# Row maxima of the first attention copied into PSUM by ScalarE for three of nine key tiles, in place of a matmul

## The chip, the cores and the metric

One core of one Trainium2 chip. The metric is device time in microseconds of one execution of the whole program; the times given are of three executions of the kernel before.

## What is computed

The reference is a chain of four residual blocks on x of shape (2, 1024, 256): a cross attention, a mixture of experts, a second narrow attention and a quantized gated feed-forward. The change touches only the first:

```python
xn = layer_norm(x, g1, b1); ln_lat = layer_norm(latents, g2, b2)
q = ln_lat @ Wq                                   # latents: layernorm of x, 2 x 1024 rows
kv = jnp.concatenate([xn, ln_lat], axis=1) @ Wkv  # xn from the context: 77 rows
weight = jnp.einsum('bhld,bhnd->bhln', q * scale, k * scale)
weight = jnp.where(full_mask[:, None, None, :], weight, neg)
weight = jax.nn.softmax(weight.astype(jnp.float32), axis=-1)
out = jnp.einsum('bhln,bhnd->bhld', weight, v)
return out.transpose(0, 2, 1, 3).reshape(b, l, heads * dim_head) @ Wout
```

There are 16 heads of 64, 1024 queries and 1101 keys for each of the two batches, all in fp32 accuracy. The softmax subtracts the largest score of a query before the exponential.

## The kernel before

`attention_phase` (L455) works on 8 pairs of heads, one pair per turn of a loop, and within a pair on 4 units j: two batches by two blocks of 512 queries. That gives 32 units. A unit holds 9 key tiles t = 0 to 8, eight of 128 keys and one of 77. The two heads of a pair lie on the lower and upper 64 partitions, so each product is a pair of matmuls, one per head.

Scores of a tile (`scores`, L834) stand with keys on the partitions and queries along the free dimension, in one of two PSUM buffers `sc` of two banks each, taken in turn. They are a sum of four terms: three products of high and low halves of k and q (each operand is split in two fp32r parts), and a fourth, all-ones weights `onesr` times `qm`, a tile that is zero but for one row per head with the negated maxima of the queries. The fourth term therefore adds the negated maximum of its query to every score. ScalarE then takes one Exp over 1024 columns (L655), and for tile 8 one with the mask as bias (L657). GpSimd adds the results up for the denominator (L602, L607), and PE multiplies them with v (`values`, L846).

The maxima of a unit are found one unit ahead. PE computes the scores a second time, queries on the partitions, from the high halves alone ("max", L801, and "cmax", L806, in three PSUM banks `side`); VectorE reduces each bank (L711, L714) and joins them to `negmax` (L719); PE transposes this ("turn", L811); VectorE copies it to `maxrow` (L725), 8 partitions of 128 values, four for each head; and SyncE moves it with two transfers (L553) into the rows of `qm` for the next unit. `qm` and the other per-unit tiles exist twice.

The order of all this is written out by hand in `unit_order`: every engine walks through the same list and passes the jobs of others by. In it "s" is a tile of scores, "v" one of values, "m" a max job, and "k" and "q" are projections for later units, whose results ScalarE copies (L631) and VectorE completes (L747). "k" jobs stand only in units 0 and 2. "sum" and "inv" (L824) are the denominator and its transposition, "out" the output product (L830, L737).

```python
first = [s[0], *m[0:2], s[1], *m[2:4], s[2], *m[4:6], *k[0], s[3], *m[6:8], s[4], *m[8:10], ("sum", 0), *v[0:4]]
second = [("inv", 0), s[5], *m[10:12], s[6], *m[12:14], *k[1], s[7], *m[14:16], *v[4:7]]
third = [("cmax", 0), ("cmax", 1), s[8], ("turn", 0), *out[0:2], *k[2], ("q", (j + 2) % UNITS), *out[2:4], *v[7:9]]
```

A tile t of scores waits on PE until Exp t-2 has freed its buffer (`exp_done`, which starts at 2). A pair of max jobs waits for two free banks, that is for VectorE's reductions of earlier jobs (`side_done`). Before tile 0 PE waits for the two transfers into `qm` (`row_in`). SyncE also loads v for the next pair of heads from device memory (L546, L547, packets of 512 bytes) after the units with odd j.

Of the kernel before, what the change touches and what calls it, by code (L numbers as in the profile page):

```python
# [6 lines left out]
ACT = mybir.ActivationFunctionType  # L7
# [11 lines left out]
P = 128  # L19
# [7 lines left out]
TB = 512  # L27
# [30 lines left out]
def f32(ap):  # L58

    return ap.bitcast(F32)  # L60
# [83 lines left out]
NKT = S // P + 1  # L144
# [286 lines left out]
UNITS = 4  # L431
# [5 lines left out]

SIDE = ("max", "cmax", "q", "k", "turn", "sum", "inv", "out")  # L440
PAIRED = ("max", "cmax", "out")

# [12 lines left out]
def attention_phase(nc, wraw, wrest, par_in, wout, mask, mask_cols, yh, yl, ctx_h, ctx_l, v_dram, x, ident):  # L455
    orders = [unit_order(j) for j in range(UNITS)]
    plan = [[job for job in order if job[0] in SIDE] for order in orders]
    flat = [job for unit in plan for job in unit]
    JOBS = len(flat)
# [4 lines left out]
    PRO = len(prologue)  # L464

    sum_at = [first_job[j] + plan[j].index(("sum", 0)) for j in range(UNITS)]
    last_out = [max(first_job[j] + n for n, (kind, _) in enumerate(plan[j]) if kind == "out") for j in range(UNITS)]
    SPLITS = sum(kind in "qk" for kind, _ in flat)  # L470
    PRO_SPLITS = sum(kind in "qk" for kind, _ in prologue)
# [8 lines left out]
    with ExitStack() as stack:  # L480
        al = Alloc(nc, stack, "att")
# [16 lines left out]
        o_sum = al.sb("o_sum", [P, 2 * P])  # L498
        ones = al.sb("ones", [P, QUARTER])
        onesr = al.sb("onesr", [P, P], F32R)  # L500
        mx = al.sb("mx", [P, 8, 3])
        negmax = al.sb("negmax", [P, 8])
        maxrow = al.sb("maxrow", [8, P], F32R)
# [5 lines left out]
        sc = [al.ps(f"sc{i}", [P, 2, TB]) for i in range(2)]  # L509
# [14 lines left out]
        high_done = al.sem("high_done")  # L524
        negmax_done = al.sem("negmax_done")
        row_in = al.sem("row_in")
        sc_ready = al.sem("sc_ready")
        exp_done = al.sem("exp_done")
        pv_done = al.sem("pv_done")
# [9 lines left out]
        @block.sync  # L539
        def _(sp):  # L540
            sp.dma_start(keep_u[:, :, :], mask.unsqueeze(0).to_broadcast([P, B, C])).then_inc(mask_in, 16)
            sp.dma_start(mcol_u[0:C, :], mask_cols).then_inc(mask_in, 16)

            def load_values(b, pair):
                rows = v_dram[b * (NKT - 1):(b + 1) * (NKT - 1), :, ds(pair * P, P)]
                sp.dma_start(v[b][:, 0:NKT - 1, :], rows.rearrange("t p n -> p t n")).then_inc(v_in[b], 16)  # L546
                sp.dma_start(v[b][0:C, NKT - 1, :], v_dram[NT + b, 0:C, ds(pair * P, P)]).then_inc(v_in[b], 16)  # L547

            def row_of_maxima(n, slot):

                sp.wait_ge(side_done, n + 1)
                for h in range(2):
                    sp.dma_start(f32(qm[slot][h * DH:h * DH + 1, :]).rearrange("o (t p) -> o t p", p=P),  # L553
                                 f32(maxrow[4 * h:4 * h + 4, :])).then_inc(row_in, 16)

            load_values(0, 0)
            load_values(1, 0)
            sp.dma_start(wo[:, :, :], wout.rearrange("(n p) d -> p n d", p=P)).then_inc(wo_in, 16)
            sp.wait_ge(qm_zero, 2)
            row_of_maxima(PRO - 2, 0)  # L560

            def pair(p, last):
                n = 0
                for j in range(UNITS):
                    for kind, i in plan[j]:
                        if kind == "turn":
                            row_of_maxima(p * JOBS + (PRO + n), (j + 1) % 2)
                        n += 1
                    if j % 2 and not last:

                        sp.wait_ge(pv_done, (p * UNITS + j + 1) * NKT + PSLOTS)
                        load_values(j // 2, p + 1)

            with sp.Fori(0, PAIRS - 1) as p:
                pair(p, False)
            pair(PAIRS - 1, True)
            sp.wait_ge(row_in, (PAIRS * UNITS + 1) * 32)

# [31 lines left out]
        @block.scalar  # L610
        def _(act):

            act.sem_inc(exp_done, 2)
            act.sem_inc(o_copied, 1)
            act.wait_ge(par_in, 16 * 4)

            def weights(p):


                for dst, src in ((wh, wraw), (wl, f32(wrest[:, :, :, :]))):  # L620
                    for s in range(2):
                        last = nc.scalar.activation(dst[:, :, s, :], src[:, :, s, ds(p * P, P)], ACT.Copy,  # L622
                                                    scale=0.125 if s == 0 else 1.0)
                last.then_inc(wh_done, 1)

            def high(kind, i, n, bank, kslot):

                act.wait_ge(side_ready, n + 1)
                w = CP if (kind, i) == ("k", 2) else TB
                dst = qh[i % 2][:, :] if kind == "q" else kh[kslot][:, i * TB:i * TB + w]  # L630
                nc.scalar.activation(dst, side[bank][:, 0:w], ACT.Copy).then_inc(high_done, 1)  # L631

            weights(0)
            for n in pro_splits:
                high(*prologue[n], n, n % SIDE_BANKS, 0)
            act.wait_ge(init_pool, 1)
            act.wait_ge(wo_in, 16)
            act.wait_ge(init_dve, 2)

            with act.Fori(0, PAIRS) as p:  # L640
                for j in range(UNITS):
                    u = p * UNITS + j
                    n = first_job[j]

                    def exponentials(t):
                        g = u * NKT + t
                        rows = P if t < NKT - 1 else C
                        act.wait_ge(sc_ready, g + 1)

                        act.wait_ge(pv_done, g + 1)  # L650
                        act.wait_ge(acc_done, g + 1)
                        src = sc[(j * NKT + t) % 2][0:rows, :, :]
                        dst = probs[(j * NKT + t) % PSLOTS][0:rows, :, :]
                        if t < NKT - 1:
                            nc.scalar.activation(dst, src, ACT.Exp).then_inc(exp_done, 1)  # L655
                        else:
                            nc.scalar.activation(dst, src, ACT.Exp, bias=mcol[0:C, j // 2:j // 2 + 1]).then_inc(exp_done, 1)  # L657

                    for kind, i in orders[j]:
                        if kind == "s":  # L660
                            exponentials(i)
                            if j == 1 and i == 1:

                                act.wait_ge(side_ready, p * JOBS + (PRO + last_out[0] + 1))
                                nc.scalar.activation(wop[:, :].unsqueeze(1), wo[:, ds(p, 1), :], ACT.Copy).then_inc(wop_done, 1)
                            if j == 2 and i == 1:
                                act.wait_ge(side_done, p * JOBS + (PRO + first_job[2]))
                                weights(p + 1)
                        elif kind in "qk":
                            high(kind, i, p * JOBS + (PRO + n), n % SIDE_BANKS, (j // 2 + 1) % 2)  # L670
                        n += kind in SIDE

                    act.wait_ge(pv_done, u * NKT + (NKT + PSLOTS))

                    act.wait_ge(side_ready, p * JOBS + (PRO + last_out[j] + 1))
                    nc.scalar.activation(o_raw[:, :], po[:, :], ACT.Copy).then_inc(o_copied, 1)

        @block.vector
        def _(dve):
# [74 lines left out]
            with dve.Fori(0, PAIRS) as p:  # L754
                n = h = 0
                for j in range(UNITS):
                    u = p * UNITS + j
                    was = (j - 1) % UNITS
                    for kind, i in orders[j]:
                        if kind not in SIDE:  # L760
                            continue
# [15 lines left out]
        def _(pe):  # L777
# [56 lines left out]
            def scores(j, t):  # L834
                rows = P if t < NKT - 1 else CP - 1
                dst = sc[(j * NKT + t) % 2]
                k_h, k_l, q_h, q_l, q_m = kh[j // 2], kl[j // 2], qh[j % 2], ql[j % 2], qm[j % 2]
                keys = slice(t * P, t * P + rows)
                terms = ((k_h, keys, q_h), (k_h, keys, q_l), (k_l, keys, q_h), (onesr, slice(0, rows), q_m))
                for m, (kk, cols, qq) in enumerate(terms):  # L840
                    for h in range(2):
                        last = pe.matmul(dst[0:rows, h, :], kk[rows_of[h], cols], qq[rows_of[h], :],  # L842
                                         start=(m == 0), stop=(m == 3))
                last.then_inc(sc_ready, 1)

            def values(j, t):  # L846
# [21 lines left out]
            with pe.Fori(0, PAIRS) as p:  # L868
                n = 0
                for j in range(UNITS):  # L870
                    u = p * UNITS + j

                    def scores_of(t):
                        g = u * NKT + t

                        pe.wait_ge(exp_done, g + 1)
                        scores(j, t)


# [1471 lines left out]
```

## Time and profile before

| | us |
|---|---|
| median of 3 runs | 1554.08 |
| lowest, highest | 1552.02, 1554.7 |
| the profiled execution | 1564.55 |
| its span, first to last instruction | 1562.8 |
| first tile of scores to last (from 109.2 us, to 1018 us) | 909 |

The profile is one execution on the hardware. The page gives each engine's busy share of the span; the timeline lists the instructions of an engine with their start, duration and, in brackets, the idle time before and what ended it; the busy time by stretch gives the same engines for a piece of the span, with the clock granted to PE (1.00 is 2.4 GHz) and the rate of the transfers. PE is the matmuls, PEld the weight loads that run beside them, DVE is VectorE, ACT ScalarE, POOL GpSimd and SP SyncE. Idle time of an engine costs nothing unless something on the path waits for it.

### The profile page before, as it was taken

How to read it: one execution, taken by the hardware profiler on the slowest of the kernel's cores; microseconds unless marked ns; L12 is line 12 of the kernel's file. 1: busy time of each engine (PE TensorE's matmuls, PEld its weight loads, DVE VectorE, ACT ScalarE, POOL GpSimd, SP SyncE). 2: the span in 40 equal slices, each digit the busy share in tenths (PEclk: the TensorE clock that was granted, in tenths of full speed). 3: DMA queues.
4: the chain of work that ended last, by engine and by line, in shares of the span. 5: the costliest groups of instructions: out<-in, count | busy, mean ns of one | idle time of the engine just before them, and what ended most of it. 6: DMA issues, size and time to landing. Idle time of an engine off the chain costs nothing. (4 is left out here: it accounts for less than half of the span.)

```text
span 1562.8 us, 24542 instructions
## 1 busy us (share of the span) xinstructions
PE 1339.6 (86%) x8338; PEld 830.5 (53%) x8349; DVE 974.6 (62%) x1751; ACT 676.9 (43%) x897; POOL 710.0 (45%) x323
## 2 busy tenths in 40 slices
PE   6969999999999999999999999979996767579208
PEld 4745555555555555555555555547665555468108
DVE  5265565556656656555656556563886598565984
ACT  5224343444443444343444344335554433347753
POOL 3416667577576675666675676632001322100000
PEclk9979999999999999999999999989997788889659
DMA  5420000000000000000000000032002000000001
GB/s 200 177 58 1 16 15 0 15 15 0 15 15 0 15 15 15 0 16 6 11 15 15 0 15 0 0 107 75 1 1 94 1 1 1 1 1 0 0 1 55
DMA packets 38122, 38.49 MB, mean 25 GB/s; under 512 B 2606, under 2 KB 34714, under 8 KB 38068
## 3 DMA queue, kind: packets, MB, share of 16 engines
q1 hardware_dynamic: 38068, 37.75, 7.3%
q8 instruction: 36, 0.59, 0.2%
q14 instruction: 18, 0.15, 0.0%
HBM read 26.49 MB, written 11.12 MB: 24 GB/s over the span
## 5 line engine op out<-in xcount | busy, mean ns | idle before, releaser
L607 POOL TENSOR_TENSOR att_acc<-att_acc,att_probs 128x1024 f32<-128x1024 f32 (+1 forms) x224 | 531.2, 2371 | 86.9 <-ACT att_probs L655 46.7
L711 DVE TENSOR_REDUCE att_mx<-att_side 128x1 f32<-128x512 f32 x528 | 339.0, 686 | 88.2 <-PE att_side L801 87.1
L655 ACT ACTIVATE att_probs<-att_sc 128x1024 f32<-128x1024 f32 x256 | 261.8, 1025 | 227.9 <-PE att_sc L842 219.6
L850 PE MATMUL att_po<-att_probs,att_v 128*64 128x512 f32 (+1 forms) x1152 | 268.5, 601 | 0.0
L602 POOL TENSOR_TENSOR att_acc<-att_probs 128x1024 f32<-128x1024 f32 x32 | 76.6, 2394 | 245.1 <-ACT att_probs L655 245.1
L850 PEld LDWEIGHTS att_po<-att_probs,att_v 128*64 128x64 f32 (+1 forms) x1152 | 74.2, 136 | 143.1 <-issue 133.2
L737 DVE SCALAR_TENSOR_TENSOR res_x<-att_side,att_o_inv,res_x 128x256 f32<-128x256 f32 x264 | 115.6, 479 | 35.6 <-PE att_side L830 25.3
L842 PE MATMUL att_sc<-att_qh,att_kh 64*128 64x512 f32 (+1 forms) x576 | 126.5, 434 | 7.0 <-ACT att_probs L655 2.8
L801 PE MATMUL att_side<-att_kh,att_qh 64*128 64x512 f32 x528 | 123.6, 463 | 6.6 <-DVE att_mx L711 5.4
L842 PE MATMUL att_sc<-att_qm,att_onesr 64*128 64x512 f32 (+1 forms) x576 | 115.1, 392 | 0.6 <-issue 0.6
L842 PE MATMUL att_sc<-att_qh,att_kl 64*128 64x512 f32 (+1 forms) x576 | 115.5, 396 | 0.0
L842 PE MATMUL att_sc<-att_ql,att_kh 64*128 64x512 f32 (+1 forms) x576 | 114.4, 392 | 0.0
L2256 PE MATMUL ffn_pm<-ffn_wt_h,res_yh 128*128 128x256 f32 x96 | 28.1, 292 | 66.1 <-DVE res_yl L2203 66.1
L657 ACT ACTIVATE att_probs<-att_sc,att_mcol 77x1024 f32<-77x1024 f32 x32 | 35.5, 1109 | 113.0 <-PE att_sc L842 113.0
L830 PE MATMUL att_side<-att_wop,att_o_raw 64*128 64x256 f32 x528 | 80.0, 398 | 5.2 <-DVE res_x L737 3.8
L842 PEld LDWEIGHTS att_sc<-att_qh,att_kh 64*128 64x128 f32 (+1 forms) x576 | 53.6, 181 | 55.2 <-issue 47.1
L801 PEld LDWEIGHTS att_side<-att_kh,att_qh 64*128 64x128 f32 x528 | 50.2, 186 | 59.7 <-DVE att_mx L711 52.2
L1549 POOL TENSOR_TENSOR nar_pr<-nar_pr,nar_tot 128x1232 f32<-128x1232 f32 x16 | 35.9, 2247 | 88.4 <-DVE nar_tot L1710 88.4
L797 PE MATMUL att_side<-res_yh,att_wh 128*128 128x512 f32 x136 | 62.7, 461 | 14.5 <-ACT att_wl L622 9.8
L1983 POOL PARTITION_ALL_REDUCE ffn_scale<-ffn_peak x5 | 2.1, 426 | 155.4 <-DVE ffn_peak L2120 123.3
L1147 ACT ACTIVATE moe_hidden<-moe_pup 128x512 bf16<-128x512 f32 (+1 forms) x96 | 50.0, 594 | 47.0 <-PE moe_pup L1384 47.0
L731 DVE RECIPROCAL att_o_inv<-att_side 128x8 f32<-128x8 f32 x33 | 6.9, 208 | 101.4 <-PE att_side L824 101.4
(314 smaller groups left out, 2444.8 us busy)
## 6 DMA issues: line engine op xcount, KB each, us to landing
v_scratch<-val_vs SPq DMA_DIRECT2D x16, 512.0 KB
att_v<-v_scratch SPq DMA_DIRECT2D x16, 512.0 KB
moe_raw<-w_upT SPq DMA_DIRECT2D x2, 1408.0 KB
res_x<-x SPq DMA_DIRECT2D x4, 512.0 KB, 6.7
moe_raw<-w_downT SPq DMA_DIRECT2D x2, 1024.0 KB, 6.4
out<-res_x SPq DMA_DIRECT2D x4, 512.0 KB, 2.9
att_qm<-att_maxrow SPq DMA_DIRECT2D x66, 2.0 KB
wv_raw<-L_xattn_Wkv SPq DMA_DIRECT2D x1, 1024.0 KB
```

What stands on the lines that cost most here:

```text
L602: nc.gpsimd.tensor_tensor(a[:, :, :], probs[(j * NKT) % PSLOTS][:, :, :], slot[:, :, :], ALU.add).then_inc(acc_done, 2)
L607: nc.gpsimd.tensor_tensor(a[0:rows, :, :], a[0:rows, :, :], slot[0:rows, :, :], ALU.add).then_inc(acc_done, 1)
L655: nc.scalar.activation(dst, src, ACT.Exp).then_inc(exp_done, 1)
L711: nc.vector.tensor_reduce(mx[:, 4 * head + tile, half:half + 1], bank[:, :], AX.X, ALU.max).then_inc(side_done, 1)
L737: last = nc.vector.scalar_tensor_tensor(out=x[:, tile + at, :], in0=bank[:, at * D:(at + 1) * D], scalar=o_inv[:, 4 * head + local + at:4 ...
L797: last = pe.matmul(bank[:, 0:w], wt[:, k, s, :], rhs, start=(m == 0), stop=(m == 5))
L801: last = pe.matmul(bank[:, :], qh[unit % 2][rows, tile * P:(tile + 1) * P], kh[kslot][rows, half * TB:(half + 1) * TB], start=True, stop=True)
L830: last = pe.matmul(bank[:, tile * D:(tile + 1) * D], o_raw[rows, local * P:(local + 1) * P], wop[rows, :], start=(tile == 0), stop=True, s ...
L842: last = pe.matmul(dst[0:rows, h, :], kk[rows_of[h], cols], qq[rows_of[h], :], start=(m == 0), stop=(m == 3))
L850: last = pe.matmul(po[rows_of[h], :], v[j // 2][0:rows, t, rows_of[h]], pr[0:rows, h, :], start=(t == 0), stop=(t == NKT - 1), skip_group_ ...
L1147: nc.scalar.activation(hidden[n % 2][0:HR[i], i, :], pup[i][0:HR[i], :], ACT.Relu).then_inc(relu_done, 1)
L1549: nc.gpsimd.tensor_tensor(p, p, tot[n % 2][:, :].unsqueeze(2).to_broadcast([P, H1, C]), ALU.mult).then_inc(norm_done, 1)
```

## The change

For key tiles 5, 6 and 8 the fourth term of the scores, the two matmuls with `onesr` and `qm`, is left out. In its place the negated maxima stand in the PSUM buffer already when the first matmul comes, and all matmuls of the tile add to it (`start=False`). For that:

- SyncE, after the two transfers into `qm`, issues eight more for each unit: each takes one of the eight rows of `maxrow` (512 bytes) and writes it to all 128 partitions of a new tile `mlaid`, [128, 2, 512]. Four belong to each head, with a semaphore for each head. They are not issued behind the last turn.
- ScalarE copies `mlaid` (1024 columns) into the buffer of tile 5 and then of tile 6 behind Exp 4, and into that of tile 8 behind Exp 6. Before the copy for tile 5 it waits for all eight transfers and for the end of Exp 4, before that for tile 8 for the end of Exp 6.
- PE waits for these copies (`laid`) at the three tiles in place of `exp_done`.

```diff
+LAY_AFTER = {4: (5, 6), 6: (8,)}
+LAID = tuple(t for after in LAY_AFTER.values() for t in after)
...
-            def row_of_maxima(n, slot):
+            def row_of_maxima(n, slot, last):
 
                 sp.wait_ge(side_done, n + 1)
                 for h in range(2):
                     sp.dma_start(f32(qm[slot][h * DH:h * DH + 1, :]).rearrange("o (t p) -> o t p", p=P),
                                  f32(maxrow[4 * h:4 * h + 4, :])).then_inc(row_in, 16)
+                if last:
+                    return
+
+
+                for h in range(2):
+                    for t in range(4):
+                        sp.dma_start(mlaid[:, h, t * P:(t + 1) * P],
+                                     f32(maxrow[4 * h + t:4 * h + t + 1, :]).unsqueeze(1).to_broadcast([1, P, P])
+                                     ).then_inc(mlaid_in[h], 16)
...
+                        for under in LAY_AFTER.get(t, ()):
+
+                            if under == LAID[0]:
+                                for h in range(2):
+                                    act.wait_ge(mlaid_in[h], u * 64 + 64)
+                                act.wait_ge(exp_done, g + 1 + 2)
+                            elif under == LAID[-1]:
+                                act.wait_ge(exp_done, g + 1 + 2)
+                            nc.scalar.activation(sc[(j * NKT + under) % 2][:, :, :], mlaid[:, :, :],
+                                                 ACT.Copy).then_inc(laid, 1)
...
-                terms = ((k_h, keys, q_h), (k_h, keys, q_l), (k_l, keys, q_h), (onesr, slice(0, rows), q_m))
+                terms = [(k_h, keys, q_h), (k_h, keys, q_l), (k_l, keys, q_h)]
+                if t not in LAID:
+                    terms.append((onesr, slice(0, rows), q_m))
                 for m, (kk, cols, qq) in enumerate(terms):
                     for h in range(2):
                         last = pe.matmul(dst[0:rows, h, :], kk[rows_of[h], cols], qq[rows_of[h], :],
-                                         start=(m == 0), stop=(m == 3))
+                                         start=(m == 0 and t not in LAID), stop=(m == len(terms) - 1),
+                                         skip_group_check=(t in LAID))
...
-                        pe.wait_ge(exp_done, g + 1)
+                        if t not in LAID:
+                            pe.wait_ge(exp_done, g + 1)
+                        else:
+                            pe.wait_ge(laid, u * len(LAID) + (LAID.index(t) + 1))
                         scores(j, t)
```

## Rows read from the trace of the kernel before

**Rows 1.** The page: busy time, share of the span and instructions of each engine.
```profile
PE 1339.6 (86%) x8338; PEld 830.5 (53%) x8349; DVE 974.6 (62%) x1751; ACT 676.9 (43%) x897; POOL 710.0 (45%) x323
```

**Rows 2.** Busy time by stretch, one stretch of 100 us inside the attention.
```profile
core 0: us, PE busy (x) PEld busy (x) DVE busy (x) ACT busy (x) POOL busy (x), PEclk, DMA share, GB/s
...
500.00:600.00 100.00, 96.58 (x608) 53.39 (x606) 60.92 (x117) 42.63 (x52) 62.95 (x27) 1.00 0.04 11
```

**Rows 3.** Timeline of PE: start, duration, what, (idle before, releaser). Turn, then tile 5.
```profile
start us, us, engine line op out<-in xcount [idle before <-releaser]
531.05 0.27 PE L811 MATMUL att_side<-res_ident,att_negmax 128*8 128x128 f32 x1 [0.20 <-DVE att_negmax L719]
...
549.20 0.51 PE L842 MATMUL att_sc<-att_qh,att_kh 64*128 64x512 f32 x2
549.54 0.40 PE L842 MATMUL att_sc<-att_ql,att_kh 64*128 64x512 f32 x2
549.78 0.40 PE L842 MATMUL att_sc<-att_qh,att_kl 64*128 64x512 f32 x2
550.01 0.41 PE L842 MATMUL att_sc<-att_qm,att_onesr 64*128 64x512 f32 x2
550.24 0.41 PE L801 MATMUL att_side<-att_kh,att_qh 64*128 64x512 f32 x2
```

**Rows 4.** Timeline of the weight loads, same unit: behind tiles 6, 7 and 8.
```profile
551.41 0.18 PEld L801 LDWEIGHTS att_side<-att_kh,att_qh 64*128 64x128 f32 x2 [0.27 <-DVE att_mx L711]
...
552.69 0.19 PEld L801 LDWEIGHTS att_side<-att_kh,att_qh 64*128 64x128 f32 x2 [0.28 <-DVE att_mx L711]
...
557.66 0.08 PEld L811 LDWEIGHTS att_side<-res_ident,att_negmax 128*8 128x8 f32 x1 [0.68 <-DVE att_negmax L719]
```

**Rows 5.** Timeline of DVE, same unit: the last six reductions for maxima.
```profile
550.67 3.85 DVE L711 TENSOR_REDUCE att_mx<-att_side 128x1 f32<-128x512 f32 x6 [1.15 <-PE att_side L801]
```

**Rows 6.** Waits, total us, times, longest, over the whole kernel.
```profile
PEld att_side L811 <- DVE att_negmax L719: 21.7, 32, 0.7
```

**Rows 7.** Timeline of ScalarE, two units: Exp, copies, and their idle times.
```profile
525.27 0.60 ACT L631 ACTIVATE att_kh<-att_side 128x512 fp32r<-128x512 f32 x1 [1.07 <-PE att_side L797]
...
538.13 0.60 ACT L676 ACTIVATE att_o_raw<-att_po 128x512 f32<-128x512 f32 x1 [2.43 <-PE att_po L850]
...
544.19 1.02 ACT L655 ACTIVATE att_probs<-att_sc 128x1024 f32<-128x1024 f32 x1 [0.25 <-PE att_sc L842]
550.46 2.19 ACT L655 ACTIVATE att_probs<-att_sc 128x1024 f32<-128x1024 f32 x2 [5.24 <-PE att_sc L842]
552.89 1.02 ACT L655 ACTIVATE att_probs<-att_sc 128x1024 f32<-128x1024 f32 x1 [0.25 <-PE att_sc L842]
```

**Rows 8.** Issues on SP, then busy time by stretch: maxima's packets, value load's packets.
```profile
558.38 1.21 SPq L553 DMA_DIRECT2D att_qm<-att_maxrow  x2
...
559.60:559.66 0.06, 0.06 (x2) 0.04 (x1) 0.06 (x1) 0.00 (x0) 0.06 (x1) 1.00 0.10 26
565.40:567.90 2.50, 2.03 (x18) 1.26 (x16) 2.42 (x4) 2.49 (x3) 0.00 (x0) 1.00 0.81 219
```

**Rows 9.** Timeline of PE: turns, values 7 and 8, tiles 0 and 5 of three units.
```profile
500.64 0.27 PE L811 MATMUL att_side<-res_ident,att_negmax 128*8 128x128 f32 x1 [0.18 <-DVE att_negmax L719]
...
520.77 0.50 PE L842 MATMUL att_sc<-att_qh,att_kh 64*128 64x512 f32 x2
...
557.66 0.27 PE L811 MATMUL att_side<-res_ident,att_negmax 128*8 128x128 f32 x1 [0.21 <-DVE att_negmax L719]
...
562.14 1.94 PE L850 MATMUL att_po<-att_probs,att_v 128*64 128x512 f32 x8
564.01 0.50 PE L842 MATMUL att_sc<-att_qh,att_kh 64*128 64x512 f32 x2
...
577.53 0.50 PE L842 MATMUL att_sc<-att_qh,att_kh 64*128 64x512 f32 x2
```

**Rows 10.** Timeline of PE and busy time by stretch around the one clock fall.
```profile
680.36 0.51 PE L842 MATMUL att_sc<-att_qh,att_kh 64*128 64x512 f32 x2 [2.43 <-issue]
...
696.79 0.50 PE L842 MATMUL att_sc<-att_qh,att_kh 64*128 64x512 f32 x2
...
681.40:688.30 6.90, 6.26 (x26) 4.13 (x23) 3.40 (x6) 3.07 (x3) 2.19 (x1) 0.51 0.03 7
```

More of the change, by code:

```diff
@@ L500, in attention_phase @@
         onesr = al.sb("onesr", [P, P], F32R)
+        mlaid = al.sb("mlaid", [P, 2, TB])
         mx = al.sb("mx", [P, 8, 3])
@@ L526, in attention_phase @@
         row_in = al.sem("row_in")
+        mlaid_in = [al.sem(f"mlaid_in{h}") for h in range(2)]
+        laid = al.sem("laid")
         sc_ready = al.sem("sc_ready")
@@ L559, in _ @@
             sp.wait_ge(qm_zero, 2)
-            row_of_maxima(PRO - 2, 0)
+            row_of_maxima(PRO - 2, 0, False)
             def pair(p, last):
@@ L566, in pair @@
                         if kind == "turn":
-                            row_of_maxima(p * JOBS + (PRO + n), (j + 1) % 2)
+                            row_of_maxima(p * JOBS + (PRO + n), (j + 1) % 2, last and j == UNITS - 1)
                         n += 1
```

## The prediction, made before the change was run

> **What bounds the kernel now.** I read the page's busy shares first: PE is busy 86% of the span, the highest share, DVE 62%, and ScalarE 43% [rows 1]. That says where to look, not what a change is worth, so the next view is the busy time by stretch. Inside the first attention (109 to 1025 us) PE is busy 96.6 of 100 us at full clock [rows 2]; ScalarE with 42.6 and the DMA engines with a 4% share have room. So a matmul taken away counts there if nothing else ends at the same moment. The timeline of one unit (one block of 512 queries for one pair of heads; there are 32, and from turn to turn one takes 26.6 or 30.4 us [rows 3, 9]) shows where something does. I count key tiles from 0 as the code does, so the change touches tiles 5, 6 and 8. The four terms of a key tile start 0.23 to 0.24 us apart, a term being the pair of matmuls of the two heads [rows 3]. That pitch is the price, not the 0.40 us that one matmul is shown to last. Where the maxima are taken, the third view is the weight loads: the pair of "max" loads behind tile 6 sat idle 0.27 us for a reduction of DVE, the pair behind tile 7 0.28 us [rows 4], and DVE runs its six reductions there without a gap, 3.85 us for six, 0.64 us each [rows 5]. Behind tile 8 the transposition of the maxima waits 0.68 us for DVE [rows 4], 21.7 us in 32 times over the kernel [rows 6]. So PE is the bound only on average; behind tiles 6, 7 and 8 it is DVE.
>
> **The matmuls taken away.** Three of nine tiles lose their fourth term, 6 matmuls a unit.
> Tile 5: between the "inv" transposition and the first "max" pair. DVE sat idle 1.15 us before the reduction that follows [rows 5], so it starts as much earlier as PE does: 0.23 us.
> Tile 6: the next "max" load already waits for the end of that reduction. A shorter one lengthens the wait from 0.27 to 0.50 us; nothing is gained.
> Tile 8: the transposition behind it waits for a chain that starts with the "cmax" matmuls ahead of tile 8. Its wait grows from 0.68 to 0.91 us; nothing again.
> So the gain is 32 x 0.232 = **7.4 us**, not 3 x 0.232 x 32 = 22.3.
>
> **The three ACTIVATEs a unit.** No row has ScalarE writing PSUM. Two copies of 512 columns take 0.60 us each, one Exp of 1024 columns 1.02 [rows 7]. The fixed part is thus about 0.17 us, and a copy of 1024 columns should be 1.02 us; bounds 0.9 and 1.3 us. The first two go behind Exp 4. From its end to tile 5 ScalarE is idle 5.2 us less the time that tile 5 takes, 3.98 us [rows 7, 3]; two copies with their waits are 2.2. The third goes behind Exp 6 and delays Exp 7 by about 0.9 us; the values matmul that reads Exp 7 comes 8.2 us after it (553.91 to 562.14) [rows 7, 9]. In units with a key job, ScalarE is idle 1.07 us there before the job's copy [rows 7], about what the third copy takes; a few tenths would land on a DVE subtraction that nothing on PE waits for until "cmax". If the copies took 2.3 us each they would reach the path; at 1.02 they cost nothing. No table load comes with them: Copy and Exp alternate now without one.
>
> **The transfers.** This is where the sum is decided. SP now issues two transfers a unit, 1.21 us together [rows 8]; the change puts eight behind them, each reading one row of 512 bytes 128 times and writing it to 128 partitions: 64 KB each, 512 KB a unit. ScalarE waits for all eight before it lays tile 5, and tile 5 on PE waits for that. Behind these are queued, on ScalarE, Exp 5 and all after it; on PE, the "max" pairs, values 4 to 8, the next "turn".
> When must they be there? From the transposition to tile 5 of the next unit there are 18.15 us (531.05 to 549.20, into odd units) and 19.87 or 20.13 us (557.66 to 577.53 and 500.64 to 520.77, into even units) [rows 3, 9], say 20.0. One copy and its waits, 1.13 us, come off: 17.0 and 18.9 us are allowed.
> When do they start? The two old issues begin at 558.38 and end at 559.59; the first packets of the first of them are at 559.60, 1.22 us after its issue [rows 8]. The new first issue is then at 559.62, its packets at 560.84: 3.18 us after the transposition.
> How long do they take? Lower bound: the issues, 0.6 us each, eight in 4.8 us; the value load moves its 512-byte packets at 219 GB/s [rows 8], which would hide under the issues. They would have landed about 9 us after the transposition, 8 us early. Upper bound: the nearest rows by source are the present transfers of the same tile, and the four packets of one, from partitions 0 to 3, go at 26 GB/s [rows 8]. 65.5 KB at 26 GB/s are 2.52 us, eight 20.2 us. These packets also end on one partition, which the new ones do not, and that is why it stays open. I take the upper bound, since all 128 reads of a transfer come from one partition, the value load reads from HBM, and nothing in the trace reads one partition fast.
> The Trainium skill speaks to this in "SBUF — State Buffer", section "Door 1: The DMA port swizzle": partitions 0 to 3 lie behind one of 16 ports, and a port moves about 27.2 GB/s. By that figure (an estimate) a transfer takes 2.41 us and eight 19.3, 0.9 us less than my sum; this trace agrees as far as its 26 GB/s go.
> With 20.2 us they land at 3.18 + 20.2 = 23.4 us and tile 5 can start at 24.5: late by 6.35 us in 17 units (the first counted with the odd ones) and by 4.5 in 15. The sum is 108 + 68 = **176 us**, less the 7.4 of tile 5, which is still gained behind the wait: +169 us.
>
> **The clock.** PE would be idle 4.5 to 6.4 us in each unit. In this trace one idle time of 2.43 us in the attention was followed 1 us later by a stretch of 6.9 us at 0.51 of the clock, which is 1.2 GHz [rows 10]; from tile 0 to tile 5 that unit took 16.43 us where another took 13.52 [rows 3, 9, 10], so a fall costs 2.9 us. With a fall in every unit 93 us, with none 0. I take three in four: +70 us.
>
> **Sum.** The profiled execution took 1564.55 us, its span 1562.8; the median of the runs is 10.5 us lower. 1564.55 + 169 + 70 = 1803.6, and against the median 1554.1 + 239 = 1793, say **1793 us**.
>
> **Rivals.**
> A, the forecast: the transfers are late in every unit. Without a clock fall 1723 us, a tenth faster transfers some 1690, a fall in every unit 1816. Own range 1690 to 1835. It decides from the point where one transfer takes over (17.0 - 3.18) / 8 = 1.73 us, 38 GB/s. Chance 0.60.
> B, faster: the transfers run nearer the pace of the value load, and only tile 5 pays: 1554.1 - 7.4 = 1546.7 us. For it: the packets spread over all destination partitions, and 219 GB/s has been reached with packets of this size. Against it: the single source partition. Chance 0.29. The Trainium skill has a figure on this side too, in "DMA: Bandwidth & Descriptors", section "Measured (HBM→SBUF, 128 partitions, SWDGE, issued from GpSimd)": 64 KB in 0.95 us. Eight in a row would be 7.6 us (an estimate) and in time. That was measured from HBM, so it would give B only if the source did not matter.
> C, faster still: the DVE waits shrink with PE's work, all three tiles pay: 1554.1 - 22.3 = 1531.8 us. Against it: DVE's reductions stand without a gap and the loads wait for them by name. Chance 0.06.
> D, no change: in time, but the gain is eaten, by copies into PSUM that take over twice the 1.02 us or by the clock, which moves single runs by a few us. 1551 to 1557 us. Chance 0.05.
>
> **Chances and range.** About 0.2% (3.1 us) can be told from no change. Faster is B and C, 0.35; same is D, 0.05; slower is A, 0.60. A alone does not hold 8 in 10, so the range reaches over D to B: 1544 to 1835 us, with A's own 1690 to 1835 beside it.
>
> **What would show it.** In the trace of the changed kernel: the eight transfers' issues 0.6 us apart behind the old two; their packets over 19 to 20 us (A) or under 10 us (B); a wait of ScalarE for the transfers into `mlaid` before its copy behind Exp 4, as long as the lateness, and none in B; PE idle 4.5 to 6.4 us before tile 5; the copy into `sc` at 0.9 to 1.3 us; the idle time of the "max" load behind tile 6 at 0.50 us and that before the transposition at 0.91; the granted clock at half behind the idle times. I am wrong if a transfer takes under 1.73 us, or if single-partition reads are slower still than 26 GB/s, which would put the time above the range.

## The result and the profile after

| | before | after |
|---|---|---|
| median, us | 1553.05 | 1735.65 |
| lowest, highest | 1546.87, 1554.7 | 1735.03, 1738.17 |
| span of the profiled execution | 1562.8 | 1733.4 |

The changed kernel is slower: the ratio is 1.1175, with a 95% interval of 1.1144 to 1.1207. That is 182.6 us between the medians and 170.6 between the two profiled spans. Ratios, here and below, leave out executions that lie over 1.5% above the fastest of their kernel; there are four such, all of the run that keeps the transfers alone.

The page of the changed kernel, busy shares and the row of the queue that loads instructions:

```profile
PE 1359.3 (78%) x8146; PEld 841.9 (49%) x8157; DVE 973.7 (56%) x1751; ACT 771.3 (44%) x993; POOL 708.6 (41%) x323
...
q8 instruction: 27, 0.44, 0.1%
```

Against [rows 1] PE's share falls from 86% to 78%, though it has six matmuls a unit less to do: it waits somewhere. The longest waits say where.

```profile
ACT att_sc L681 <- DMA att_mlaid<-att_maxrow: 242.2, 32, 9.3
...
PE att_sc L869 <- ACT att_sc L681: 147.1, 32, 6.3
```

ScalarE waits 242 us for the transfers, once in each of the 32 units, and PE 147 us behind it for the copies. The timeline of PE in two units shows this place (compare [rows 3, 9]): the turn, the last work before tile 5, tile 5 with its idle time, the next turn.

```profile
582.87 0.27 PE L836 MATMUL att_side<-res_ident,att_negmax 128*8 128x128 f32 x1 [0.43 <-DVE att_negmax L744]
...
602.61 0.44 PE L849 MATMUL att_side<-res_ident,att_o_sum 128*128 128x128 f32 x2
606.30 0.51 PE L869 MATMUL att_sc<-att_qh,att_kh 64*128 64x512 f32 x2 [3.25 <-ACT att_sc L681]
...
616.36 0.27 PE L836 MATMUL att_side<-res_ident,att_negmax 128*8 128x128 f32 x1 [0.44 <-DVE att_negmax L744]
...
639.97 0.79 PE L869 MATMUL att_sc<-att_qh,att_kh 64*128 64x512 f32 x2 [5.34 <-ACT att_sc L681]
...
650.35 0.27 PE L836 MATMUL att_side<-res_ident,att_negmax 128*8 128x128 f32 x1 [0.44 <-DVE att_negmax L744]
```

From turn to tile 5 there are now 23.43 us (582.87 to 606.30) into an even unit and 23.61 (616.36 to 639.97) into an odd one, where there were 20.0 and 18.15. From tile 5 to the next turn there are 10.06 us (606.30 to 616.36) in this even unit; in the odd one after it there are 10.38, where the kernel before has 8.46. SyncE and ScalarE in the same even unit, and the tile `mlaid` over the whole kernel (count, duration in ns min/median/max, first and last start):

```profile
583.58 1.33 SPq L559 DMA_DIRECT2D att_qm<-att_maxrow  x2
584.95 13.18 SPq L567 DMA_DIRECT2D att_mlaid<-att_maxrow  x8
```

```profile
605.22 1.97 ACT L681 ACTIVATE att_sc<-att_mlaid 128x1024 f32<-128x1024 f32 x2 [6.22 <-DMA att_mlaid<-att_maxrow]
607.32 1.96 ACT L670 ACTIVATE att_probs<-att_sc 128x1024 f32<-128x1024 f32 x2
```

```profile
L567 SPq DMA_DIRECT2D att_mlaid<-att_maxrow x256: 537/1966/2729, 105.8 to 1177.3; - x128
L681 ACT ACTIVATE att_sc<-att_mlaid x96: 1010/1027/1032, 125.8 to 1191.7; 128x1024 f32<-128x1024 f32 x96
...
DMA to landing us min/median/max: 4.4/9.4/10.3
```

The eight issues take 13.18 us and not 4.8: the first three take 0.6 us each, as predicted, and from the fourth on each takes about 2 us (the median of all is 1.97). The last transfers are under way for 9 to 10 us. ScalarE starts its copy at 605.22, 22.35 us after the turn. The packets themselves, with the next stretch beside them (columns as in [rows 2]):

```profile
core 0: us, PE busy (x) PEld busy (x) DVE busy (x) ACT busy (x) POOL busy (x), PEclk, DMA share, GB/s
619.90:638.60 18.70, 14.54 (x95) 7.08 (x93) 9.40 (x17) 6.33 (x7) 9.48 (x4) 1.00 0.65 28
637.50:644.30 6.80, 4.33 (x20) 3.44 (x22) 1.81 (x3) 3.94 (x4) 1.46 (x1) 0.61 0.04 3
```

A unit's 512 KB take 18.7 us at 28 GB/s, 2.34 us for a transfer. The second row is a clock fall behind the wait: 0.61 of the clock on the average of a stretch that begins at full clock and is at 1.2 GHz for most of it.

Adding the starts of the turn and of tile 5 over all 32 units in both timelines gives the account. From turn to tile 5: +144.3 us. From tile 5 to the turn: +35.3, which is -7.7 of the shorter tile and +43.0 of clock falls. Ahead of the first turn -0.9, behind the last one -8.1 (the later phases, which the change doesn't touch; over all the profiled kernels here they differ by 10 us). Together these are the 170.6 us. In the kernel before, one unit held the pause and the fall of [rows 10], 5.4 us; without these the first item is 149.7.

### The profile page after: what moved, and what is told of

It is laid out like the page before. It is cut to its first block and busy times, and to the rows that moved or that the text cites. A ratio compares the mean times of both kernels' runs of the same rounds, so it can differ in the third digit from the quotient of the medians.

```text
span 1733.4 us, 24670 instructions
## 1 busy us (share of the span) xinstructions
PE 1359.3 (78%) x8146; PEld 841.9 (49%) x8157; DVE 973.7 (56%) x1751; ACT 771.3 (44%) x993; POOL 708.6 (41%) x323
## 5 line engine op out<-in xcount | busy, mean ns | idle before, releaser
L670 ACT ACTIVATE att_probs<-att_sc 128x1024 f32<-128x1024 f32 x256 | 261.2, 1024 | 83.7 <-PE att_sc L869 77.7
L869 PE MATMUL att_sc<-att_qh,att_kh 64*128 64x512 f32 (+1 forms) x576 | 141.0, 485 | 152.2 <-ACT att_sc L681 147.1
L681 ACT ACTIVATE att_sc<-att_mlaid 128x1024 f32<-128x1024 f32 x96 | 96.1, 1022 | 243.2 <-DMA att_mlaid<-att_maxrow 242.2
L869 PEld LDWEIGHTS att_sc<-att_qh,att_kh 64*128 64x128 f32 (+1 forms) x576 | 60.9, 207 | 206.0 <-ACT att_sc L681 156.5
L826 PE MATMUL att_side<-att_kh,att_qh 64*128 64x512 f32 x528 | 131.2, 493 | 6.8 <-DVE att_mx L736 5.4
L869 PE MATMUL att_sc<-att_qh,att_kl 64*128 64x512 f32 (+1 forms) x576 | 127.7, 438 | 0.0
L869 PE MATMUL att_sc<-att_ql,att_kh 64*128 64x512 f32 (+1 forms) x576 | 127.0, 436 | 0.0
L826 PEld LDWEIGHTS att_side<-att_kh,att_qh 64*128 64x128 f32 x528 | 56.5, 210 | 57.0 <-DVE att_mx L736 49.1
L822 PE MATMUL att_side<-res_yh,att_wh 128*128 128x512 f32 x136 | 67.3, 495 | 13.2 <-ACT att_wl L637 9.8
L869 PE MATMUL att_sc<-att_qm,att_onesr 64*128 64x512 f32 x384 | 76.8, 395 | 0.0
L869 PEld LDWEIGHTS att_sc<-att_qh,att_kl 64*128 64x128 f32 (+1 forms) x576 | 61.1, 208 | 16.5
```

What stands on the lines that cost most here:

```text
L681: nc.scalar.activation(sc[(j * NKT + under) % 2][:, :, :], mlaid[:, :, :], ACT.Copy).then_inc(laid, 1)
L822: last = pe.matmul(bank[:, 0:w], wt[:, k, s, :], rhs, start=(m == 0), stop=(m == 5))
L826: last = pe.matmul(bank[:, :], qh[unit % 2][rows, tile * P:(tile + 1) * P], kh[kslot][rows, half * TB:(half + 1) * TB], start=True, stop=True)
```

## Experiments

All ratios are against the kernel before, run on the same chip.

**The source or the packets?** The eight transfers read a constant tile that lies on all partitions.

```diff
-    sp.dma_start(mlaid[:, h, t * P:(t + 1) * P],
-                 f32(maxrow[4 * h + t:4 * h + t + 1, :]).unsqueeze(1).to_broadcast([1, P, P])
-                 ).then_inc(mlaid_in[h], 16)
+    sp.dma_start(mlaid[:, h, t * P:(t + 1) * P], spread[:, :]).then_inc(mlaid_in[h], 16)
```

> The changed kernel with the same eight transfers of 64 KB a unit, of 512-byte packets to all partitions, but read from a constant tile that lies on all 128 partitions, in place of one row of the maxima each (so tiles 5, 6 and 8 subtract a constant and not the maxima). Theory S, the source partition sets the pace: the packets of a transfer go at some 200 GB/s, the issues of 0.6 us set the pace, all eight have landed 9 us after the turn, ScalarE doesn't wait for them, and the time is 1546 us. Rival N, the number and size of the packets or their destination set the pace: nothing changes, 18.8 us of packets a unit, some 1736 us.

Measured: 1544.83 us, ratio 0.9923 (0.9893 to 0.9954). The tile `mlaid` and one stretch of its packets:

```profile
L568 SPq DMA_DIRECT2D att_mlaid<-att_spread x256: 526/601/612, 105.7 to 986.0; - x128
L681 ACT ACTIVATE att_sc<-att_mlaid x96: 1008/1028/1031, 118.5 to 1000.6; 128x1024 f32<-128x1024 f32 x96
...
DMA to landing us min/median/max: 1.8/1.9/2.0
...
305.30:310.20 4.90, 4.90 (x32) 2.53 (x32) 2.61 (x7) 1.24 (x3) 0.00 (x0) 1.00 0.38 107
```

As many packets, as large, to the same places: issue to landing falls from 9.4 to 1.9 us, every issue takes SyncE 0.6 us, and the 512 KB pass in 4.9 us, at the pace of the issues. No wait of ScalarE for them is left. The source sets the pace, and some 190 us hang on it: the 182.6 us, and what tile 5 gains once nothing waits.

**Half the bytes.** Only the four transfers of the first head.

```diff
-                for h in range(2):
+                for h in range(1):
                     for t in range(4):
```

> The changed kernel with only the four transfers of the first head, those of the second are left out and its half of the tile is a constant. Theory S (2.35 us for each transfer, one after the other): the four take 9.4 us, land 12.5 us after the turn, 4.5 us ahead of need; no wait of ScalarE, no idle time of PE before tile 5, 1546 us. Rival L, a fixed latency of single-source transfers or of the wait: the lateness falls less than by half, and the time stays over 1600 us.

Measured: 1543.99 us, ratio 0.9919 (0.9885 to 0.9954). The four take 9.7 us at 27 GB/s, 2.4 us for a transfer, and no one waits. So it is bytes from this source over time, not a latency.

**The traffic without the wait.** No copies, all nine fourth terms back, and the transfers still issued; VectorE waits for them before it writes `maxrow` again.

```diff
-                    for under in LAY_AFTER.get(t, ()):
...
-                if t not in LAID:
+                if True:
                     terms.append((onesr, slice(0, rows), q_m))
+                        for h in range(2):
+                            dve.wait_ge(mlaid_in[h], units * 64)
```

> The eight transfers are issued as in the changed kernel, but no copy is made and nothing on PE or ScalarE waits for them; all nine tiles keep their fourth term. Theory W, only the wait costs: as the kernel before within 0.2%, 1553 us, with 18.8 us of packets a unit beside it. Rival T, the traffic itself (two thirds of the time packets on one port, SP's issues held up to 2 us each, the load of the values queued behind) slows the loop: 1560 us or more, by the load of the values or the row of the maxima coming late.

Measured: ratio 1.0002 (0.9962 to 1.0041), from eight executions of 1548 to 1571 us. Four more took 1580 to 1582 us and are not in it, while the kernel before stayed between 1551 and 1566 us in its 24. So this doesn't settle tenths of a per cent, and it leaves open whether the traffic costs some 25 us in single executions. It is not where 180 us go. The profiled execution shows a pause of PE for which nothing it waits for is recorded, of the kind of [rows 10], but longer:

```profile
229.83 0.80 PE L861 MATMUL att_sc<-att_qh,att_kh 64*128 64x512 f32 x2 [6.47 <-issue]
...
236.81 0.58 PE L861 MATMUL att_sc<-att_qm,att_onesr 64*128 64x512 f32 x1 [2.78 <-issue]
```

Both stand at one turn of the loop over pairs, and the clock fell behind them: from turn to tile 5 this unit takes 32.7 us, where others of its kind take 19.9. The other six turns of the loop have no such pause. One such pause of 13 us more or less would give the spread of the single executions; that is argued, as only one execution was profiled.

**The copies without the transfers.** The tile that ScalarE copies is a constant.

```diff
-                for h in range(2):
-                    for t in range(4):
-                        sp.dma_start(mlaid[:, h, t * P:(t + 1) * P],
-                                     f32(maxrow[4 * h + t:4 * h + t + 1, :]).unsqueeze(1).to_broadcast([1, P, P])
-                                     ).then_inc(mlaid_in[h], 16)
...
-                                for h in range(2):
-                                    act.wait_ge(mlaid_in[h], u * 64 + 64)
+            nc.gpsimd.memset(mlaid[:, :, :], -20.0)
```

> The changed kernel without the eight transfers: the tile that ScalarE copies holds a constant (so tiles 5, 6 and 8 subtract a constant and not the maxima). Three copies a unit, six matmuls fewer. My account: only tile 5 pays, 32 x 0.23 = 7.4 us, 1545.7 us against 1553.1, ratio 0.995. Rival C, all three tiles pay: 22 us, 1531 us, ratio 0.986. Rival D, the copies into PSUM cost what is gained: ratio 1.000 or above.

Measured: 1545.26 us, ratio 0.9931 (0.9908 to 0.9955). The wait behind tile 8 and the copies:

```profile
PEld att_side L826 <- DVE att_negmax L734: 29.2, 32, 0.9
...
L671 ACT ACTIVATE att_sc<-att_mlaid x96: 1008/1028/1031, 118.5 to 1000.7; 128x1024 f32<-128x1024 f32 x96
```

A copy into PSUM takes 1.028 us. From tile 5 to the turn it is 8.23 and 10.06 us in all units, 7.6 us less than before in the sum. The time gained between the medians, about 11 us, is more than these 7.6; see the next pair.

**Which tile pays?** The copy for tile 5 alone, and those for tiles 6 and 8 alone, from the same constant: the first and the second line below, one for each kernel.

```diff
+LAY_AFTER = {4: (5,)}
...
+LAY_AFTER = {4: (6,), 6: (8,)}
```

> As e4_copies_only, but with the copy for tile 5 alone; tiles 6 and 8 keep their fourth term (tile 5 subtracts a constant and not the maxima). My account, the whole gain is tile 5's: 1545 us, the ratio of e4_copies_only (0.993), from tile 5 to the next turn 8.23 and 10.06 us as there. Rival, each tile pays a third: 0.9977.

> The counterpart: copies for tiles 6 and 8, not for tile 5, from a constant. My account: nothing gained, ratio 1.000, 8.47 and 10.30 us from tile 5 to the turn as in the kernel before, with the waits behind both tiles grown by 0.23 us. Rival, each tile pays a third: 0.9954.

Measured: tile 5 alone 1544.1 us, ratio 0.9927 (0.9911 to 0.9943), as much as all three. Tiles 6 and 8: 1551.76 us, 0.9984 (0.9971 to 0.9997), and from tile 5 to the turn 8.46 and 10.30 us, as before. The weight loads behind tiles 6, 7 and 8 in the second, against [rows 4]:

```profile
552.17 0.19 PEld L816 LDWEIGHTS att_side<-att_kh,att_qh 64*128 64x128 f32 x2 [0.52 <-DVE att_mx L726]
...
553.45 0.18 PEld L816 LDWEIGHTS att_side<-att_kh,att_qh 64*128 64x128 f32 x2 [0.29 <-DVE att_mx L726]
...
558.41 0.08 PEld L826 LDWEIGHTS att_side<-res_ident,att_negmax 128*8 128x8 f32 x1 [0.91 <-DVE att_negmax L734]
```

The wait behind tile 6 has grown from 0.27 to 0.52 us and that of the turn from 0.68 to 0.91, by what was saved. The 0.16% that are left are not in this stretch. All kernels with fewer matmuls than the one before lack the pause of [rows 10] in their profiled execution, here 5.4 us less from turn to tile 5 over all units; that it is this which the rest of the medians comes from is argued, not shown.

**The clock.** PE gets useless matmuls where it waited: 14 of 512 columns in even units, 25 in odd ones.

```diff
                         if kind == "s":
+                            if i == LAID[0]:
+                                bank_free(n)
+                                for _ in range(FILL[j % 2]):
+                                    pe.matmul(side[n % SIDE_BANKS][:, :], onesr[:, :], qm[j % 2][:, :],
+                                              start=True, stop=True)
                             scores_of(i)
```

> The changed kernel with its late transfers, and 14 (even units) or 25 (odd units) matmuls of 512 columns of no use ahead of tile 5, 3.0 and 5.4 us of them, where PE otherwise waits for the copies; their results are overwritten. Theory K, the idle time brings the clock down and the falls cost 43 us of the 180: nearly no falls in the attention, about 1693 us. Rival, the stretch from tile 5 to the turn is longer by something else that the transfers do: the time stays at 1736 us or grows.

Measured: 1789.12 us, ratio 1.1513 (1.1484 to 1.1541): the total went the other way. PE in two units, then tile 0 at a turn of the loop, then the queue that loads instructions:

```profile
588.87 6.08 PE L952 MATMUL att_side<-att_qm,att_onesr 128*128 128x512 f32 x25
594.88 0.50 PE L870 MATMUL att_sc<-att_qh,att_kh 64*128 64x512 f32 x2
...
603.10 0.27 PE L837 MATMUL att_side<-res_ident,att_negmax 128*8 128x128 f32 x1 [0.43 <-DVE att_negmax L745]
...
623.03 3.52 PE L952 MATMUL att_side<-att_qm,att_onesr 128*128 128x512 f32 x14
626.47 0.50 PE L870 MATMUL att_sc<-att_qh,att_kh 64*128 64x512 f32 x2
...
636.54 0.27 PE L837 MATMUL att_side<-res_ident,att_negmax 128*8 128x128 f32 x1 [0.43 <-DVE att_negmax L745]
...
537.64 0.80 PE L870 MATMUL att_sc<-att_qh,att_kh 64*128 64x512 f32 x2 [6.58 <-issue]
...
q8 instruction: 90, 1.47, 0.3%
```

In the place that the test was made for it says what theory K says: from tile 5 to the turn 8.22 and 10.07 us, in 31 of 32 units, where the changed kernel had falls in 28. With no idle time ahead of it there is no fall, and nothing else that the transfers do makes this stretch longer. But at each of the seven turns of the loop PE stands still for some 7 us ahead of tile 0, then works at half clock, and the transfers no longer set the pace there. From turn to tile 5 these seven units hold 31 to 39 us instead of 24, 87 us more together; over all units this stretch grew by 92 us, against 42 us that the missing falls gave back. Packets of 16 KB for instructions come with it: 90 on that queue against 27 in the changed kernel and 36 in the one before.

**Fewer instructions for the same filling.** 3 or 6 fp32 matmuls of 512 columns.

```diff
+                                    pe.matmul(side[n % SIDE_BANKS][:, :], wo[:, 0, 0:P], wo[:, 2:4, :],
+                                              start=True, stop=True)
+FILL = (3, 6)
```

> The filler of e7_filler from fewer instructions: 3 (even units) or 6 (odd units) fp32 matmuls of 512 columns ahead of tile 5 in place of 14 or 25 fp32r ones, about 2.6 and 5.1 us. In e7_filler the falls behind tile 5 were gone, but at each turn of the loop over pairs PE stood still for 7 us before tile 0. Theory K with I (that pause comes from the longer instruction stream of PE): no pause, no falls, the 43 us of the clock back, about 1693 us. Rival: the pause comes from the filler's work or from the transfers, and stays: 1780 us.

Measured: 1783.68 us, ratio 1.1486 (1.1446 to 1.1526). The falls behind tile 5 are gone again (8.22 us in odd units), the pause is not:

```profile
PE att_sc L870 <- issue: 70.0, 13, 7.7
...
q8 instruction: 90, 1.47, 0.3%
```

The expectation fell in its second half. An fp32 matmul shows as two in PE's records, so a turn of this loop has 708 matmuls, against 696 in the kernel before, which pauses once, and 672 in the changed one, which never does. The number of instruction packets goes the same way: 27 in all ten kernels without a pause, 36 in the two with all nine fourth terms and one pause (the kernel before and the transfers alone), 90 in the two fillers. So the length may still be the cause, with a limit near the length of the loop before, but a filler that keeps the loop short wasn't tried, and this stays open.

**Two groups of partitions side by side?** The same eight transfers, the heads in turn.

```diff
-                for h in range(2):
-                    for t in range(4):
+                for t in range(4):
+                    for h in range(2):
```

> The changed kernel with the eight transfers issued head by head in turn (rows 0, 4, 1, 5, ...), so that neighbours in the queue read from partitions 0 to 3 and 4 to 7. Theory O, the queue works them off one after the other: 18.8 us of packets as before, 1736 us. Rival P, two groups of partitions are read side by side: 9.4 us of packets, in time, 1545 us.

Measured: 1544.52 us, ratio 0.9941 (0.992 to 0.9963). An exchange of two lines, with the same maxima in the same places, takes away 191 us of the changed kernel and leaves it 0.6% under the kernel before. The issues, the packets of a unit, and what is left of ScalarE's wait:

```profile
555.19 8.57 SPq L567 DMA_DIRECT2D att_mlaid<-att_maxrow  x8
...
529.80:540.50 10.70, 10.53 (x75) 6.18 (x77) 8.22 (x16) 5.92 (x7) 3.34 (x3) 1.00 0.68 49
...
ACT att_sc L681 <- DMA att_mlaid<-att_maxrow: 7.6, 17, 0.8
```

The queue does work on neighbours at once. 512 KB pass in 10.7 us at 49 GB/s. In the order of the change the neighbours came from partitions 0, 1, 2 and 3, which gained nothing from it; now they come from 0 and 4, 1 and 5. The changed kernel itself has one such pair of neighbours, where the transfer from partition 3 is followed by that from 4. Its packets up to there, around it, and after it:

```profile
619.90:629.20 9.30, 9.30 (x67) 5.47 (x65) 6.89 (x12) 5.21 (x6) 2.33 (x1) 1.00 0.69 26
629.20:630.50 1.30, 1.12 (x14) 0.35 (x10) 1.30 (x4) 1.05 (x2) 1.22 (x2) 1.00 0.72 59
630.50:638.40 7.90, 4.12 (x22) 1.26 (x18) 1.21 (x4) 0.06 (x1) 5.93 (x3) 1.00 0.60 25
```

So what limits a source here is not the single partition but something that partitions 0 to 3 share and 4 to 7 have once more. With the source the exchange also alternates the two semaphores and the two halves of `mlaid`. The kernel with the spread source has both in the old order and its packets are fast, so they don't make a packet slow; that they play no part in the overlap wasn't tested apart. A shared way out is how the Trainium skill draws it in "SBUF — State Buffer", section "Door 1: The DMA port swizzle": 0 to 3 and 4 to 7 lie behind two ports of some 27.2 GB/s each. This trace agrees, with 26 GB/s while the packets come from one of the groups, and 59 and 49 where they come from both. The same page says in "Can I just issue two DMAs to hit both halves?" that two transfers at once, on partitions 0 and 64, serialize, at a gain of 6% when measured. Here, with sources in turn from 0 to 3 and from 4 to 7, the eight pass at 1.75 times the rate of the old order (49 against 28 GB/s), and the measurement decides; a pair at 0 and 64 was not run.

**Another way for the maxima.** One transfer to device memory and one back to all partitions, in packets of 4 KB.

```diff
+                sp.dma_start(m_dram[:, :], f32(maxrow[:, :])).then_inc(m_out, 16)
+                sp.wait_ge(m_out, unit * 16 + 16)
+                sp.dma_start(mlaid[:, :, :].rearrange("p h q -> p (h q)"),
+                             m_dram.rearrange("(o r) q -> o (r q)", o=1).to_broadcast([P, 8 * P])).then_inc(mlaid_in[0], 16)
```

> The changed kernel with another way for the maxima: one transfer of the 8 rows to device memory (4 KB), a wait of SyncE for it, and one transfer from there to all 128 partitions in packets of 4 KB, in place of the eight. Theory S (the source group sets the pace): the 512 KB no longer come from four partitions at a time; landed some 7 us after the turn, ScalarE doesn't wait, 1545 us against 1554.5, ratio 0.993. Rival: the detour's two latencies or 128 reads of the same 4 KB are as slow, and it stays above 1.0.

Measured: 1545.62 us, ratio 0.9945 (0.993 to 0.996). The packets of a unit, and the two transfers:

```profile
502.00:504.40 2.40, 2.40 (x14) 0.83 (x14) 1.89 (x5) 0.19 (x1) 0.00 (x0) 1.00 0.68 218
...
L566 SPq DMA_DIRECT2D m_scratch<-att_maxrow x32: 451/459/468, 104.7 to 981.4; - x32
L568 SPq DMA_DIRECT2D att_mlaid<-m_scratch x32: 342/348/360, 106.1 to 982.8; - x32
...
DMA to landing us min/median/max: 3.3/3.7/3.9
```

Two issues in place of eight; the 512 KB go in 2.4 us at 218 GB/s and no one waits for them.

**The smallest version.** The heads in turn, and only tile 5 laid.

```diff
-LAY_AFTER = {4: (5, 6), 6: (8,)}
+LAY_AFTER = {4: (5,)}
```

> The heads alternate in the queue as in e8_heads_alternate, and only tile 5 is laid; tiles 6 and 8 have their fourth term back. My account: the same time as with three tiles, ratio 0.993 to 0.994, 8.23 and 10.06 us from tile 5 to the turn. Rival: the copies for tiles 6 and 8 carried a part of that gain, 0.996 or more.

Measured: 1544.95 us, ratio 0.9943 (0.9925 to 0.9962), the same as with three tiles. The three versions that beat both kernels can't be told apart by these intervals; this one makes one copy a unit instead of three.

**Late transfers, later reader.** The slow order of the change, but only tile 8 is laid.

```diff
-LAY_AFTER = {4: (5, 6), 6: (8,)}
+LAY_AFTER = {6: (8,)}
```

> The eight transfers in the slow order of the changed kernel, but the first reader later: only tile 8 is laid, behind Exp 6, some 21.5 (odd units) and 23.5 us (even units) after the turn, when the transfers land after 22 to 23.4 us. My account: ScalarE waits up to 2 us in odd units, its copy is still ready before tile 8 (25 us after the turn), nothing on PE waits, ratio 1.000. Rival: any wait of ScalarE for the transfers is carried on to Exp 7 and PE, 1.01 or more.

Measured: 1551.99 us, ratio 0.9984 (0.9969 to 1.0). ScalarE waits 17 times, at most 2.0 us, and nothing on PE does. The same slow transfers cost some 180 us or nothing, by where their first reader stands.

## Why the prediction was right, and where its terms were off

- What bounds the kernel, and what the matmuls are worth: as predicted, 0.23 us for tile 5 and nothing for tiles 6 and 8. (The first two terms of the tile in [rows 3] start 0.34 us apart, not 0.23 to 0.24; the fourth term, the one that goes, has the price that was read.) The changed kernel has the two waits at the values named, 0.51 and 0.91 us:

```profile
608.28 0.19 PEld L826 LDWEIGHTS att_side<-att_kh,att_qh 64*128 64x128 f32 x2 [0.51 <-DVE att_mx L736]
...
616.36 0.08 PEld L836 LDWEIGHTS att_side<-res_ident,att_negmax 128*8 128x8 f32 x1 [0.91 <-DVE att_negmax L744]
```

  Tile 5 to turn is 10.06 us where it was 10.30, and the two kernels with some of the copies show it tile by tile. Rival C is out.
- The copies: 1.028 us each, 1.02 expected; they cost nothing, as the kernel with the copies and without the transfers shows.
- The transfers: right in kind and nearly in size. 18.7 us a unit where 20.2 were taken. Within one group of partitions the rate is the predicted 26 GB/s; what makes the whole shorter is the 1.3 us at 59 GB/s where the two groups meet. The first packets came 3.3 to 3.4 us after the turn instead of 3.18. Tile 5 started 23.7 us after the turn on the average, predicted 24.5, and 0.8 us in 32 units are the 26 us between 176 and the 149.7 measured.
- That its row gave the right rate was luck. In [rows 8] the four packets of 512 bytes move at 26 GB/s with a DMA share (the busy share of the 16 DMA engines) of 0.10; in the changed kernel 26 GB/s stand beside a share of 0.69. Worked out from share, rate and 16 engines (an estimate), a packet took 0.03 us there and 0.22 us here; with the spread source it is 0.03 us again. The four packets were thus not held up by their source, they were only few and came one behind the other, and a row of them could not show a limit. That the two rates are the same number is a coincidence.
- The reason given, "all 128 reads of a transfer come from one partition", named the wrong thing: the alternating heads and the three stretches above point to the group of four, and the loop order alone would have put the change on the side of rival B. The issues were taken at 0.6 us throughout; that they grow to 2 us while earlier transfers are under way was not foreseen, and cost nothing here.
- The clock: in proportion the term that was mis-sized most. Falls came in 28 of 32 units, more than the three in four assumed, but cost 43.0 us in the sum, 1.5 each and not 2.9. The 2.9 were read from a stretch ahead of tile 5 that PE fills with five tiles. Here the 28 stretches at half clock last 171 us together, six of them only 3.4 us, the others 6.8 as in [rows 10]. They begin 20 to 25 us after the turn: 47 of the 171 us lie ahead of tile 5, mostly within the wait itself, where they cost nothing, and 124 behind it, which would cost 62 us (an estimate) if PE were never idle there. That the rest was taken from PE's idle time behind tiles 5 to 8 is argued, not shown.
- The sum: 239 us predicted, 182.6 measured. 26 of the difference are the transfers' pace and 27 the clock; the later phases differ by a few us between executions. The value of 1735.65 us lies in A's own range, in its lower third. The lower end of that range, 1690, does not follow from its own terms: a tenth off 20.2 us is 2.0 us a unit, 65 us in all, which makes 1658 us without a clock fall and 1728 with the 70 us of falls.

## What to carry to other kernels

Price a transfer by its source as well as by its bytes and its destination: a row that one partition holds and 128 partitions get is limited by the group of partitions that the row shares its way out with, and neighbours in the queue should come from different groups. Before taking a rate from a row, look whether the engines were busy in it: a few packets show no limit. For a transfer that someone waits for, compute the moment of landing against that of the first reader: here 17 us were allowed (into odd units) and 22 to 23 were needed, and a late reader or an exchanged loop order took the whole cost away. A matmul saved in front of a wait for another engine only lengthens that wait; look for the tile behind which nobody else is due.

## What the runs showed that was not expected

- Neighbouring transfers of one queue are worked on side by side, but only from different groups of source partitions: 26 GB/s while they come from partitions 0 to 3 in a row, 49 GB/s in turn with 4 to 7, 107 GB/s (at the pace of the issues) from all 128.
- Issues behind transfers that are not done take longer: about 2 us from the fourth of a unit on, 2.7 at most, instead of 0.6.
- A filler against clock falls can cost more than the falls: 43 us of them went, and pauses of PE of some 7 us at the turns of its loop came, in both fillers, with 90 instruction packets instead of 27.
